# Expert layers by token halves, an early router on one tile, and the next batch's rows measured ahead

## The diff under test

- The projection's tile pair 4 is made around the turning of tile 0 alone; column 0 of that goes to a small tile `first`, split in two, which the router reads. The router stands before the turning of half 0, and tile pair 6 behind that.
- Normalisation in this stage goes by tile pairs (`measure`, `normalise`), with semaphores of its own.
- Both expert layers go by token halves: first layer of half 0 with both experts, second layer of tiles 0 to 3, first layer of half 1, second layer of tiles 4 to 7. Turnings of half 1 and of the next batch's halves stand between.
- The next batch's rows (1 MB) are loaded ahead of the router's result, and VectorE measures them while the first expert layer runs, before its half 1 low parts.

```diff
@@ -163,6 +163,8 @@
         mv = sb("mv", [P, NT, 2])
         var = sb("var", [P, NT])
         rstd = sb("rstd", [P, NT])
+        first_full = sb("first_full", [P, ND])
+        first = sb("first", [P, 2, ND], F32R)
         with ExitStack() as a:
             hT = sb("hT", [P, 2, ND, L], F32R, a)
         spare = sb("spare", [P, 2 * ND * L])
@@ -659,12 +661,38 @@
                                    start=q == 0, stop=q == ND - 1)
                     i.then_inc(ready[b], 1)
 
+            def turn_first():
+
+                b = bk.take(pe, ("first",), until=at("first_hi", 1))
+                pe.wait_ge(*at("hrow_done", LN_MOE * NT + 1))
+                for dt in range(ND):
+                    i = tr(ps[:, b, dt * P:(dt + 1) * P], hrow[:, 0, dt * P:(dt + 1) * P], ident[:, :])
+                i.then_inc(ready[b], 1)
+
             def route():
 
-                h_ready(LN_MOE, 0)
+                pe.wait_ge(*at("first_lo", 1))
                 b = bk.take(pe, ("router",))
-                split_mm(ps[0:1, b, 0:EXPERTS], lambda a, q: hT[:, a, q, 0:1], lambda a, q: wr[:, a, q, :], ND)\
+                split_mm(ps[0:1, b, 0:EXPERTS], lambda a, q: first[:, a, q:q + 1], lambda a, q: wr[:, a, q, :], ND)\
                     .then_inc(ready[b], 1)
+
+            def first_layer(k, h):
+
+                pe.wait_ge(*at("w1_split", k + 1))
+                for n in range(ND):
+                    b = bk.take(pe, ("moe1", k, h, n), until=at("egelu_done", (h * TOPK + k) * ND + n + 1))
+                    split_mm(ps[:, b, :], lambda a, q: w1s[:, k, a, q, n * P:(n + 1) * P],
+                             lambda a, q: hT[:, a, q, h * HALF:(h + 1) * HALF], ND).then_inc(ready[b], 1)
+
+            def second_layer(t):
+
+                b = bk.take(pe, ("moe2", t))
+                pe.wait_ge(*at("egelu_done", TOPK * ND * (t // 4 + 1)))
+                for u in range(2):
+                    for n in range(TOPK * ND):
+                        i = mm(ps[:, b, u * D:(u + 1) * D], geT[:, n, (t + u) * P:(t + u + 1) * P],
+                               w2e[:, n // ND, n % ND, :], start=n == 0, stop=n == TOPK * ND - 1)
+                i.then_inc(ready[b], 1)
 
             for bi in range(B):
                 begin(bi)
@@ -746,46 +774,45 @@
                     return i
 
                 pe.wait_ge(*at("oT_done", HEADS - 2))
-                first = [(t, bk.take(pe, ("out1", t))) for t in (0, 2)]
-                for t, b in first:
-                    for u in range(2):
-                        attended(t, u, b, range(HEADS // 2 - 1))
+                last = (HEADS // 2 - 1,)
+                early = range(HEADS // 2 - 1)
+                b0 = bk.take(pe, ("out1", 0))
+                b2 = bk.take(pe, ("out1", 2))
+                attended(0, 0, b0, early)
+                attended(0, 1, b0, early)
+                attended(2, 0, b2, early)
                 pe.wait_ge(*at("oT_done", HEADS))
-                for t, b in first:
-                    attended(t, 0, b, (HEADS // 2 - 1,))
-                    attended(t, 1, b, (HEADS // 2 - 1,)).then_inc(ready[b], 1)
+                attended(0, 0, b0, last)
+                attended(0, 1, b0, last).then_inc(ready[b0], 1)
+                attended(2, 1, b2, early)
+                attended(2, 0, b2, last)
+                attended(2, 1, b2, last).then_inc(ready[b2], 1)
                 bk.low = 0
-                for t in (4, 6):
-                    b = bk.take(pe, ("out1", t))
-                    for u in range(2):
-                        if (t, u) == (NT - 2, 1):
-                            route()
-                        i = attended(t, u, b, range(HEADS // 2))
-                    i.then_inc(ready[b], 1)
-                    if t == NT - 4:
-                        normed(LN_MOE, 0)
-
+                b = bk.take(pe, ("out1", 4))
+                attended(4, 0, b, range(HEADS // 2))
+                turn_first()
+                attended(4, 1, b, range(HEADS // 2)).then_inc(ready[b], 1)
+                route()
+                normed(LN_MOE, 0)
+                b = bk.take(pe, ("out1", 6))
+                attended(6, 0, b, range(HEADS // 2))
+                attended(6, 1, b, range(HEADS // 2)).then_inc(ready[b], 1)
+
+                h_ready(LN_MOE, 0)
+                for k in range(TOPK):
+                    first_layer(k, 0)
                 normed(LN_MOE, 1)
+                second_layer(0)
+                second_layer(2)
+                h_ready(LN_MOE, 1)
                 for k in range(TOPK):
-                    pe.wait_ge(*at("w1_split", k + 1))
-                    for h in range(NHALF):
-                        if k == 0 and h:
-                            h_ready(LN_MOE, h)
-                        for n in range(ND):
-                            b = bk.take(pe, ("moe1", k, h, n), until=at("egelu_done", (k * NHALF + h) * ND + n + 1))
-                            split_mm(ps[:, b, :], lambda a, q: w1s[:, k, a, q, n * P:(n + 1) * P],
-                                     lambda a, q: hT[:, a, q, h * HALF:(h + 1) * HALF], ND).then_inc(ready[b], 1)
+                    first_layer(k, 1)
                 if bi + 1 < B:
-                    for h in range(NHALF):
-                        normed(LN_NEXT, h)
-                for t in range(0, NT, 2):
-                    b = bk.take(pe, ("moe2", t))
-                    pe.wait_ge(*at("egelu_done", ND * NHALF + ND * (t // 4 + 1)))
-                    for u in range(2):
-                        for n in range(TOPK * ND):
-                            i = mm(ps[:, b, u * D:(u + 1) * D], geT[:, n, (t + u) * P:(t + u + 1) * P],
-                                   w2e[:, n // ND, n % ND, :], start=n == 0, stop=n == TOPK * ND - 1)
-                    i.then_inc(ready[b], 1)
+                    normed(LN_NEXT, 0)
+                second_layer(4)
+                if bi + 1 < B:
+                    normed(LN_NEXT, 1)
+                second_layer(6)
 
 
         @block.scalar
@@ -963,11 +990,17 @@
                         if (u, n) in HIGH_AT:
                             high(HIGH_AT[u, n])
                 summed(HEADS - 1, 1)
+                b = bk.wait(act, ("first",))
+                for dt in range(ND):
+                    args = {"bias": modb[:, 1, 2, dt:dt + 1], "scale": modb[:, 1, 3, dt:dt + 1]}
+                    A(first_full[:, dt:dt + 1], ps[:, b, dt * P:dt * P + 1], ACT.Identity, **args)
+                    q = A(first[:, 0, dt:dt + 1], ps[:, b, dt * P:dt * P + 1], ACT.Identity, **args)
+                q.then_inc(s["first_hi"], 1)
                 for h in range(NHALF):
                     normed(LN_MOE, h, modb[:, 1, 2:4])
-                for k in range(TOPK):
-                    act.wait_ge(*at(f"expert_loaded{k}", 16 * 3))
-                    for h in range(NHALF):
+                    for k in range(TOPK):
+                        if h == 0:
+                            act.wait_ge(*at(f"expert_loaded{k}", 16 * 3))
                         for n in range(ND):
                             b = bk.wait(act, ("moe1", k, h, n))
                             A(geT[:, k * ND + n, h * HALF:(h + 1) * HALF], ps[:, b, :], ACT.Gelu,
@@ -1179,6 +1212,34 @@
                     V.tensor_tensor(v[:, 2, :], work[:, 3, :], v[:, 1, :], ALU.add)
                     dve.drain()
                 return V.tensor_tensor(dst, spectrum(j), Kf[:, i - j, :, :], ALU.mult)
+
+            def measure(c):
+
+                for t in (2 * c, 2 * c + 1):
+                    V.bn_aggr(mv[:, t, :], stat[:, t, :])
+                dve.drain()
+                V.tensor_scalar(var[:, 2 * c:2 * c + 2], mv[:, 2 * c:2 * c + 2, 1], EPS, None, ALU.add)\
+                    .then_inc(s["var_moe"], 1)
+
+            def normalise(c):
+
+                dve.wait_ge(*at("rstd_moe", c + 1))
+                for t in (2 * c, 2 * c + 1):
+                    V.tensor_scalar(hrow[:, t, :], x[:, t, :], mv[:, t, 0:1], rstd[:, t:t + 1],
+                                    ALU.subtract, ALU.mult).then_inc(s["hrow_done"], 1)
+
+            def split_expert(k):
+                dve.wait_ge(*at(f"w1_loaded{k}", 16))
+                split([w1s[:, k, a, :, :] for a in range(2)], w1e[:, k, :, :], s["w1_split"])
+
+            def measure_next():
+                dve.wait_ge(*at("x_next_loaded", 16))
+                stats(xn, range(NT))
+                dve.drain()
+                for t in range(NT):
+                    V.bn_aggr(mv[:, t, :], stat[:, t, :])
+                dve.drain()
+                V.tensor_scalar(var[:, :], mv[:, :, 1], EPS, None, ALU.add).then_inc(s["var_next"], 1)
 
             def skip_and_gate(ip):
 
@@ -1289,34 +1350,47 @@
                 scale(HEADS - 2)
                 invert(HEADS - 1)
                 scale(HEADS - 1)
-                add_to_x("out1", 0, gates[:, 2, :])
-                normed(LN_MOE, 0, x)
-                h_low(LN_MOE, 0)
+                add_to_x("out1", 0, gates[:, 2, :], tiles=(0,))
```

(73 more changed lines are left out.)

## The program it belongs to

```python
x = x + ga * _L1_attn_ref(h, L1_attn_Wq, L1_attn_Wk, L1_attn_Wv, L1_attn_Wo)
h = _layernorm(x, axis=-1) * (1 + cb) + sb
x = x + gb * _L1_ffn_ref(h, L1_ffn_Wr, L1_ffn_br, L1_ffn_W1, L1_ffn_b1, L1_ffn_W2, L1_ffn_b2)
...
def _L1_ffn_ref(x, Wr, br, W1, b1, W2, b2):
    scores0 = x[:, 0, :] @ Wr + br
    _, idx = jax.lax.top_k(scores0, k)
    W1g, b1g = (W1[idx], b1[idx])
    W2g, b2g = (W2[idx], b2[idx])
    h = jnp.einsum('bsd,bkde->bkse', x, W1g) + b1g[:, :, None, :]
    h = jax.nn.gelu(h, approximate=False)
    o = jnp.einsum('bkse,bkef->bksf', h, W2g) + b2g[:, :, None, :]
    return jnp.sum(o, axis=1) / k
```

## The kernel as it stood

| | before |
|---|---|
| device time, median of 3 runs | 1976.02 us (1970.32 to 1976.5) |
| profiled execution, its own time | 1987.1 us |
| its span | 1985.3 us |
| TensorE busy | 1790.3 us, 90% |
| VectorE busy | 1455.8 us, 73% |
| ScalarE busy | 997.5 us, 50% |
| GpSimd busy | 684.9 us, 35% |
| granted TensorE clock, mean | 0.942 |
| chain that ended last | TensorE 69%, VectorE 12%, ScalarE 5%, issue 4% |

### One profiled run, no edit

The page is one execution under the profiler, slowest core; times in us unless marked ns, Lnnn a source line. Parts: engine busy times, 40 slices in busy tenths (PEclk is TensorE's granted clock), DMA queues, the critical chain, the costliest instruction groups (busy, mean ns, idle before and its releaser), DMA issues.

```text
span 1985.3 us, 27255 instructions
## 1 busy us (share of the span) xinstructions
PE 1790.3 (90%) x9220; PEld 1445.2 (73%) x9220; DVE 1455.8 (73%) x2643; ACT 997.5 (50%) x2142; POOL 684.9 (35%) x709
## 2 busy tenths in 40 slices
PE   6778879999988969999989979999999996999997
PEld 3657767777777857777877767777777785777786
DVE  4468877887468777887566887888746887888744
ACT  1132446777341437777632325677734143776742
POOL 0023244544123144553323234454412414455321
PEclk7879989999989979999989988999999997999999
DMA  6330054443060043443251024445225004354311
GB/s 241 110 129 1 9 157 112 98 123 76 28 259 1 1 127 102 124 109 80 50 217 54 0 57 125 107 99 132 60 71 211 1 1 127 102 131 125 77 28 48
DMA packets 90127, 184.14 MB, mean 93 GB/s; under 512 B 28991, under 2 KB 43135, under 8 KB 86790
## 3 DMA queue, kind: packets, MB, share of 16 engines
q1 hardware_dynamic: 82694, 168.77, 29.2%
q10 hardware_dynamic: 7296, 13.63, 2.4%
HBM read 125.46 MB, written 46.94 MB: 87 GB/s over the span
## 4 chain that ended last, share of the span: by engine, by line
PE 69%; DVE 12%; ACT 5%; issue 4%; DVEq 3%; POOL 3%; DMA 1%; ACTq 1%; SPq 1%; POOLq 0%; another core or an unknown queue 0%
PE ps L434 9%; PE ps L557 8%; PE ps L577 7%; PE ps L579 6%; PE ps L600 6%; PE ps L597 6%; PE ps L598 6%; PE ps L744 6%; PE ps L440 4%; PE ps L786 3%; PE ps L646 2%; PE ps L583 2%; PE ps L494 1%; PE ps L512 1%; ACT hT L823 1%
## 5 line engine op out<-in xcount | busy, mean ns | idle before, releaser
L1145 DVE CUSTOM_DVE_ANT_0 ps<-ps,mrow 128x128 f32<-128x128 f32 (+7 forms) x512 | 385.0, 765 | 118.2 <-PE ps L557 116.2
L1376 POOL TENSOR_TENSOR psplit<-pT,psplit 128x384 fp32r<-128x384 f32 (+3 forms) x320 | 302.3, 958 | 427.2 <-ACT psplit L866 425.1
L866 ACT ACTIVATE psplit<-ps 128x512 fp32r<-128x512 f32 (+3 forms) x768 | 373.2, 486 | 0.0
L865 ACT ACTIVATE pT<-ps 128x512 f32<-128x512 f32 (+3 forms) x512 | 256.7, 501 | 170.3 <-PE ps L583 91.0
L557 PE MATMUL ps<-khl,qhh 128*128 128x512 f32 (+3 forms) x768 | 252.9, 394 | 61.0 <-DMA qhh<-psplit 38.0
L577 PE MATMUL ps<-qhh,khl 128*128 128x512 f32 (+3 forms) x768 | 271.8, 354 | 7.6 <-ACT psplit L866 7.0
L579 PE MATMUL ps<-q,k 65*128 65x512 f32 (+3 forms) x768 | 268.5, 350 | 0.0
L597 PE MATMUL ps<-psplit,vhi 128*65 128x512 f32 (+3 forms) x768 | 264.8, 345 | 0.0
L600 PE MATMUL ps<-psplit,vhi 128*65 128x512 f32 (+3 forms) x768 | 259.8, 338 | 0.0
L598 PE MATMUL ps<-psplit,vlo 128*65 128x512 f32 (+3 forms) x768 | 259.3, 338 | 0.0
L557 PEld LDWEIGHTS ps<-khl,qhh 128*128 128x128 f32 x768 | 132.2, 202 | 80.1 <-issue 59.3
(11 more groups left out here) (188 smaller groups left out, 3402.8 us busy)
## 6 DMA issues: line engine op xcount, KB each, us to landing
qhh<-q_scratch SPq DMA_DIRECT2D x112, 256.0 KB, 5.1
q_scratch<-hrow SPq DMA_DIRECT2D x24, 1024.0 KB, 7.1
mix<-inverse_scratch SPq DMA_DIRECT2D x64, 256.0 KB, 3.5
q<-q_scratch SPq DMA_DIRECT2D x56, 256.0 KB, 4.6
Kf<-kf_scratch SPq DMA_DIRECT2D x3, 3072.0 KB, 20.5
khl<-k_scratch SPq DMA_DIRECT2D x24, 256.0 KB, 7.7
sgn<-sgn_scratch SPq DMA_DIRECT2D x6, 1024.0 KB, 14.1
x<-in_x SPq DMA_DIRECT2D x5, 1024.0 KB, 5.5
```

The source lines that it names most:

```text
L865: A(full(n)[:, 0:hi - lo], ps[:, b, 0:hi - lo], ACT.Exp, scale=SCALE)
L866: A(psplit[:, n % PRING, 0, 0:hi - lo], ps[:, b, 0:hi - lo], ACT.Exp, scale=SCALE)\
L1145: V.tensor_tensor_reduce(out=v, in0=v, in1=mrow[:, L - n:L], scale=1.0, scalar=-3e38, op0=ALU.add, op1=ALU.max, accum_out=mx[:, u % 2, i:i ...
L1376: G.tensor_tensor(psplit[:, n % PRING, 1, 0:m], full(n)[:, 0:m], psplit[:, n % PRING, 0, 0:m].bitcast(F32), ALU.subtract)\
```

## On the chip

Change in run time: -2.2%.

| | before | after |
|---|---|---|
| device time, median | 1975.62 us (1970.32 to 1976.5) | 1931.01 us (1928.46 to 1938.91) |
| ratio | | 0.9775, 95% interval 0.9751 to 0.9799 |
| profiled execution's span | 1985.3 us | 1926.5 us |
| granted TensorE clock, mean | 0.942 | 0.964 |
| TensorE busy | 1790.3 us | 1761.5 us |

The change saves 44.6 us. The two profiled executions stand further apart, 58.8 us. They also differ in the setup ahead of the first batch: from 25 to 60 us the granted clock was 0.54 in the one and 1.00 in the other. Kernels of the experiments with the same setup showed 0.53, 0.54, 0.71 or 1.00 there, so that part is not put down to the change.

What follows compares the result with a forecast made beforehand. TensorE was taken as nearly the whole path where the change acts. Boundaries of 60.1 us instead of 68.2 save 8 us at each of three, plus 4 us in the last batch: 28 us, forecast 1949 us, range 1939 to 1963 us.

Steps and rivals of the forecast that it cites:

- The mechanism at the boundary: Projection to second expert layer: half 0's second-layer work and earlier-requested split weights fill TensorE's waits; 68.2 us becomes 60.1 us.
- holes that were not there: At each boundary, about 1.5 us of TensorE waits were expected to remain after the change.
- 57.8 us of work: TensorE's boundary need, unbroken at full clock: 240 matmuls 52.0 us, four turnings 4.8 us, router and first tile about 1 us.
- waiting for the last head: In the output projection: 0.8 us added, since less projection work stands before the last head.
- For the last batch 4 us were taken: End of the last batch: a gain of 4 us, as it has no next rows and a new wait.
- The new wait for its last gelu: Last batch's expert layers: a new wait, given no separate size, named in taking 4 us there.
- the sum of 28 us: Whole kernel: 8 us less at each of three boundaries plus 4 us in the last batch.
- a term put at nothing: Next attention's projection stage: the prediction listed no gain there and no price for declaring tiles.
- A cap that was not met: Boundary's end: next batch's weights, practically landed by 1042 us, cap the gain; the new end near 1043 us just clears them.
- The other side: Each batch: VectorE's stricter order holds TensorE twice, low clock behind each, about 1984 us; chance of slower 0.03.

## Looking back

### Why the forecast had the right direction and too small a gain

The forecast was 1949 us with a range from 1939 to 1963 us, 27 us gained; measured were 1931.01 us, 44.6 us gained (ratio 0.9775, 0.9751 to 0.9799).

**The main cause.** TensorE no longer stands still between the output projection and the next batch, and its clock no longer falls there. Those stretches took 67.8, 68.0, 67.8 and 63.2 us before and 57.5, 58.2, 58.0 and 57.1 us after, 36.0 us less. Two parts of the change bring about half of it each. With only the expert layers' order put back, a gap of 3.96 us (4.36 in the last batch) for VectorE's norm returned, and the kernel took about 20 us more than the changed one. With only the router put back on the whole first half, TensorE waited 2.7 to 3.2 us a batch for the expert weights, and the kernel took about 17 us more. Loading the next rows early brought nothing that a time showed, and some 1.4 us a boundary in the trace. The norms by tile pairs were in all these kernels, and what they bring by themselves was not tried.

**The mechanism at the boundary was forecast rightly.** It was said that half 0's expert work would fill TensorE's wait, that the earlier router would make the weights ready in time, and that the low clock behind the gap would go. The profile after shows a granted clock of 1.00 in all four stretches, against 0.92 and 0.95. The Trainium skill ("TensorE: Matmul & The Clock Gate", What's actually happening) states that "the default state is throttled, and activity releases the throttle"; the traces agree, with 0.50 (1.2 of 2.4 GHz) from 1015 to 1020 us, where a gap of 4.78 us ended in the kernel before, and 1.00 over the whole boundary without the gap.

**The steps that failed: holes that were not there.** The sum gave 60.1 us for a boundary: 57.8 us of work, 0.8 us of waiting for the last head and 1.5 us for holes that were thought to stay. The work was nearly right (57.0 us busy), and so was the wait for the last head, which took 0.5, 1.2 and 1.0 us. At the three boundaries it was all of TensorE's idle time: the 1.5 us of other holes measured nothing. So 10.0 us a boundary were gained instead of 8. For the last batch 4 us were taken and 6.1 came. It had the same gap before (4.77 us) and, behind it, 13.21 us for 48 matmuls of the first layer, which now take 5.8 us for each 24. The new wait for its last gelu was there, but only 0.87 us. Together these terms hold 8 of the 17.6 us missed; another 1 us is that the sum of 28 us was put down as 27.

Within the work one price was too low and others too high. An expert matmul in three parts takes 5.84/24 = 0.243 us even at full clock, not the 0.217 of a projection matmul. A turning of a half took 1.04 us instead of 1.21, or 0.87 us in the chain of waits. The router and the first tile took 0.4 us in the chain instead of 1.

**The step that failed: a term put at nothing.** 8.6 us came from the projection stage of the next attention, 41.4 to 41.9 us before and 39.3 to 40.0 us after, in all four batches. No line of the diff acts there. The diff adds two small tiles ahead of hT, and they move hT and everything behind it by 64 bytes. With these tiles alone added to the kernel before, unused, the stages took 39.3 to 39.7 us and the time fell by 8 to 17 us (ratio 0.9937). With the whole change, but its tiles placed at the end, the stages were back at 41.5 to 42.2 us and the ratio was 0.9804. The forecast gave the declaration of tiles no price.

The step from 64 bytes to 2 us is seen in part. A group of 24 matmuls that read hT and `wqkv` took 5.86 us at the old place and 5.73 to 5.79 us at two others. The turning behind it came 0.1 us earlier, and then VectorE's low part (the part of hT left over from its rounded high part) started just ahead of a subtraction of GpSimd instead of just behind it. Behind it, the two low parts took 3.47 us and TensorE waited 1.78 us; ahead of it, 0.69 and 1.05 us, with 0.66 us of waiting. Over the traces of all eight kernels, with four batches each, the second group started 11.3 to 11.4 us after the first in all eight batches at the old place, and 10.1 to 10.2 us after it in all 24 at the others. So 1.2 us of the stage's 2 us go with the order of the two engines. The rest goes with a lower granted clock behind it, 0.72 against 0.77, which seven of the 24 batches at the other places showed too. Why the old place costs the 0.1 us stays open. Where hT starts within 128 bytes is not the reason: moved by 128 bytes, the kernel gained the same (ratio 0.994). That the order of the two engines makes the 1.2 us is read from the traces and was not tried by itself.

**A cap that was not met.** It was said that the load of the next batch's weights would just clear the earlier end. It did, with 5 us of room, as the stretches of the changed kernel show (the last two columns are the DMA share and GB/s):

```profile
1005.00:1010.00 5.00, 5.00 (x28) 4.17 (x27) 2.78 (x4) 3.83 (x6) 1.63 (x1) 1.00 0.83 328
1010.00:1015.00 5.00, 5.00 (x29) 4.46 (x28) 3.09 (x5) 3.01 (x5) 0.00 (x0) 1.00 0.03 11
```

The queue was nearly empty by 1010 us, and the next batch began at 1015.4 us without a wait. The forecast held the loads where they had been, but they moved too: the last one was issued 33.7 us after the first output matmul instead of 36.2 us.

**The other side.** The strongest way to a slower kernel was said to be that VectorE's stricter order holds TensorE twice in a batch, for about 1984 us. Nothing of it was seen: VectorE had room, since it measured the next rows between 992.2 and 995.6 us while TensorE turned half 1 and went on.

### What to carry to other kernels

Where an engine waits for a norm of the second half, look for work of the first half that is complete through all its layers; it fills the whole wait only if its own inputs (here the routed weights) are asked for early enough. Here either move alone left TensorE waiting 2.7 to 4.4 us a batch for its input. Price the clock with the gap, as removing a wait of 4 to 5 us also removed the slow matmuls behind it. And compare the stages that a diff does not touch: a new tile in the list moves all tiles behind it, and a kernel with the tile alone tells that part from the rest.

### What the runs showed that was not expected

- The place of tiles in SBUF changed the time of this kernel by 0.6% (ratios 0.9937 and 0.994 for 64 and 128 bytes) with the same instructions on every engine.
- Two instructions of VectorE and GpSimd that become ready within 0.1 us of each other went one way at one place of the tiles and the other way at two others, and 1.1 us of TensorE's wait (1.78 against 0.66 us) went with it.
- With the router put back on the whole first half, gaps of 2.70 and 2.91 us left 24 matmuls at 5.73 us, one of 3.21 us made them 7.35 us and one of 3.12 us 8.55 us. The length of the gap alone did not tell the price.
